# First attention: the value projection of a context tile moves behind the first half of the key projection of the second layer

**Profiler page.** How to read it: one execution, slowest core, us unless ns; L and a number is a source line. 1 busy time by engine, 2 the same in 40 slices (tenths; PEclk the granted TensorE clock), 3 DMA queues, 4 the chain that set the end, 5 groups by cost and what they waited for, 6 DMA issues and landing times. The chain is left out here.

```text
span 846.2 us, 16470 instructions
## 1 busy us (share of the span) xinstructions
PE 775.2 (92%) x6160; PEld 573.4 (68%) x6160; DVE 567.2 (67%) x976; ACT 363.2 (43%) x710; POOL 317.5 (38%) x246
## 2 busy tenths in 40 slices
PE   6899999999988998789989999999999999999895
PEld 3676677677674556567767767767777677677683
DVE  4787777769662675684684774864955946837866
ACT  6646555574643322353353343243343433533321
POOL 2744653555351331543352352433423423513010
PEclk9999999999999999989999999999999999999996
DMA  7522202201115310021210310210300301100002
GB/s 287 174 81 75 72 9 68 74 29 45 50 51 139 113 50 21 1 75 50 101 51 1 99 50 0 99 50 0 134 14 30 119 0 50 50 0 26 1 1 101
DMA packets 35412, 51.65 MB, mean 61 GB/s; under 512 B 5676, under 2 KB 17964, under 8 KB 35380
## 3 DMA queue, kind: packets, MB, share of 16 engines
q1 hardware_dynamic: 35235, 50.93, 18.4%
q10 hardware_dynamic: 144, 0.29, 0.1%
HBM read 40.73 MB, written 10.49 MB: 61 GB/s over the span
## 5 line engine op out<-in xcount | busy, mean ns | idle before, releaser
L1243 POOL TENSOR_TENSOR g_qsw<-g_qsw,att_sinq 128x512 f32<-128x512 f32 x64 | 82.5, 1293 | 190.1 <-ACT g_qsw L1161 190.1
L87 PE MATMUL att_a_ps<-att_xTh,att_wql 128*128 128x512 f32 x256 | 106.5, 416 | 15.7 <-DVE g_qcos L1292 11.1
L1161 ACT ACTIVATE g_qsw<-att_a_ps 64x512 f32<-64x512 f32 x128 | 75.8, 592 | 97.6 <-PE att_a_ps L87 80.4
L1292 DVE TENSOR_TENSOR g_qcos<-att_a_ps,att_cosq 128x512 f32<-128x512 f32 x64 | 44.1, 689 | 85.9 <-ACT g_qsw L1161 85.8
L87 PE MATMUL att_a_ps<-att_xTh,att_wqh 128*128 128x512 f32 x256 | 100.4, 392 | 0.0
L87 PE MATMUL att_a_ps<-att_xTl,att_wqh 128*128 128x512 f32 x256 | 100.4, 392 | 0.0
L87 PE MATMUL att_a_ps<-g_woh,g_ol 128*128 128x512 f32 x224 | 90.6, 404 | 0.0
L87 PE MATMUL att_a_ps<-g_woh,g_oh 128*128 128x512 f32 x224 | 88.7, 396 | 0.0
L87 PE MATMUL att_a_ps<-g_wol,g_oh 128*128 128x512 f32 x224 | 88.3, 394 | 0.0
L1179 ACT ACTIVATE g_oh<-g_o_ps 128x256 fp32r<-128x256 f32 x128 | 42.1, 381 | 98.0 <-PE g_o_ps L1467 97.7
L1350 DVE SCALAR_TENSOR_TENSOR all_x_all<-att_a_ps,all_small,all_x_all 128x512 f32<-128x512 f32 x64 | 47.9, 749 | 50.9 <-PE att_a_ps L87 50.9
(11 more groups left out here) (185 smaller groups left out, 1674.6 us busy)
## 6 DMA issues: line engine op xcount, KB each, us to landing
att_wq_land<-in_wq SPq DMA_DIRECT2D x8, 1024.0 KB, 7.0
att_wo_land<-in_wo SPq DMA_DIRECT2D x8, 1024.0 KB, 5.2
k_scratch<-a_krot SPq DMA_DIRECT2D x8, 512.0 KB, 2.6
v_scratch<-a_vrow SPq DMA_DIRECT2D x8, 512.0 KB, 3.6
att_kT<-k_scratch SPq DMA_DIRECT2D x8, 512.0 KB, 5.0
att_vr<-v_scratch SPq DMA_DIRECT2D x8, 512.0 KB, 3.3
a_ctx_t<-in_ctx SPq DMA_DIRECT2D x8, 256.0 KB, 3.7
a_land<-in_wk SPq DMA_DIRECT2D x8, 256.0 KB, 3.9
```

What stands on the lines that cost most here:

```text
L87: last = pe.matmul(out, w, m, start=(k == 0 and n == 0), stop=(k == k_steps - 1 and n == 2))
L1161: act.activation(qsw[h:h + 64, i % 2], bank("q", i, first)[64 - h:128 - h, :], ACT.Copy)\
L1243: pool.tensor_tensor(t, t, sinq[:].rearrange("p (o q) -> p o q", o=1).broadcast_to([P, D // SEQ, SEQ]), ALU.mult).then_inc(s["qsin"], 1)
L1292: dve.tensor_tensor(qcos[:, i % 2].rearrange(per_seq, q=SEQ), bank("q", i, first)[:].rearrange(per_seq, q=SEQ), cosq[:].rearrange("p (o q) ...
```

**Starting point.**

| | us |
|---|---|
| median of 3 runs | 847.52 (847.06 to 847.94) |
| profiled execution, its own time | 848.11 |
| its span | 846.2 |
| TensorE busy | 775.2 (92%) |
| VectorE busy | 567.2 (67%) |
| ScalarE busy | 363.2 (43%) |
| GpSimd busy | 317.5 (38%) |

**Computes.**

```python
q = _pointwise(Wq, bq, x); k = _pointwise(Wk, bk, cond); v = _pointwise(Wv, bv, cond)   # layer 0
dots = jnp.einsum('bhdt,bhdtw->bhtw', qh, k_win) * scale
attn = jax.nn.softmax(dots, axis=-1)
out = jnp.einsum('bhtw,bhdtw->bhdt', attn, v_win)
...
k = (key @ wk)...; v = (value @ wv)...                                                  # layer 1, of the same context
```

**Change tried.** In every turn but the first (`before` is true there), `project_v` and its wait for the gather move from ahead of the first half of the key projection to behind it, ahead of the turning of the softmax. The first turn keeps its order.

```diff
                 score(p, 0)
-                after(pe, s["att"], 2 * p - 1)
-                project_v(p)
                 if not before:
+                    project_v(p)
                     pe.wait_ge(s["ctx_lo"], KT)
                 pe.wait_ge(s["wlo"], p + 1)
                 after(pe, s["v0_ev"], p)
                 k_proj(p, 0).then_inc(s["k0"], 1)
+                if before:
+                    pe.wait_ge(s["att"], 2 * p - 1)
+                    project_v(p)
                 pe.wait_ge(s["limited"], 2 * p + 1)
                 if before:
                     turn(p - 1, 1)
```

**After the run.** Change in run time: -1.6%.

| | before | after |
|---|---|---|
| median, us | 847.73 (4 runs, 847.06 to 848.12) | 833.96 (4 runs, 832.48 to 835.2) |
| profiled execution, its own time, us | 848.11 | 833.03 |
| its span, us | 846.2 | 831.2 |
| TensorE busy, us | 775.2 | 766.5 |
| mean granted clock of the span | 0.973 | 0.979 |

The change makes the kernel faster: the ratio is 0.9838, 95% interval 0.9817 to 0.9858, or 13.8 us.

The account below looks back on a forecast made before the run. The prediction took TensorE to set the pace in the context-tile loop, busy nearly all of a 28.3 us turn. Its sum was 847.5 - 7.6 (turns) - 0.4 (low-clock stretches) = 839.5 us, likely between 834.5 and 843.0 us.

Parts of the forecast that it names:

- The value projection's wait for VectorE's gather is TensorE's one large wait, and the key projection can fill it.: Context-tile loop: TensorE waits 9.3 us in seven waits for the gather; the key projection's first half fits into this wait.
- About 1.0 us a turn at full clock and 1.2 us in the others come back, 7.6 us in all.: Context-tile loop, seven turns: four full-clock turns gain 1.0 us each, three with lower clock 1.2 us each, 7.6 us together.
- The part held back: ScalarE in each turn: the moved value bias delays the copies by some 0.3 us, so not all of 1.33 us returns.
- Less idle time may spare some low-clock stretches; 0.4 us for that.: TensorE's clock: shorter idle time may spare some low-clock stretches, one costing about 1.5 us; 0.4 us counted in all.
- The value path may become the wait.: Value path before the value turn: seven turns each lose the 1.3 us won and 0.3 us more, 849.6 us; slower: 0.02.

**Why the forecast had the direction right and the size wrong.**

The forecast was 839.5 us, in a range of 834.5 to 843.0; measured were 833.96, so 13.8 us of gain stand where 8.0 were expected. The main cause of the measured gain is that TensorE no longer stands idle for 1.3 us a turn between the scores and the value projection, and this pays twice: in the wait itself and in the clock behind it. From the first to the last gather of the loop the kernel before takes 210.66 us. With useless matmuls in the idle time, the turn being as long as a full-clock turn of the kernel before (28.25 us), it takes 202.80 us: 7.9 us less, with no low clock left in it (median time 842.16 us against 847.04). With the change it takes 194.32 us: 8.5 us more come from the wait leaving the chain. Of the 7.9 us, 6.2 us (4 x 1.56) are shown to hang on this idle time; 1.6 us are a fifth low-clock stretch at another wait, whose going stays open.

- *The value projection's wait for VectorE's gather is TensorE's one large wait, and the key projection can fill it.* Right. The wait of 9.3 us in seven turns is gone, and with the wait put back ahead of the key projection, all else in the new order, the kernel took 848.94 us, no faster than before.
- *About 1.0 us a turn at full clock and 1.2 us in the others come back, 7.6 us in all.* Right in kind, a little low. Full-clock turns went from 28.26 us to 27.07, which is 1.2 us, and the sum is 8.5 us. The forecast also counted four turns at full clock and three at the lower one; it was three and four, which moves its sum by 0.2 us only. The part held back was over-sized: TensorE's wait for ScalarE's value copy grew from 0.23 to 0.44 us a turn, by 0.2 and not 0.3 us.
- *Less idle time may spare some low-clock stretches; 0.4 us for that.* This is the term that failed: it measured 6.2 us for the four stretches behind this wait, and 7.9 us for all five that left the stage. The profile before had it: every other turn with a mean granted clock of 0.94, a value projection of 1.70 us instead of 1.12 behind the wait, and a price of about 1.5 us each. What wasn't drawn from them is that the clock fell behind this very wait in four turns (from 47, 105, 163 and 221 us), so that the stretches were to be priced as its consequence: 4 x 1.56 = 6.2 us. That they are its consequence is shown both ways: with the idle time filled or gone there were none of these stretches, and with the wait put back in the new order there were four again. A fifth stretch, 1.6 us, at 248 us, stood behind another wait, for GpSimd. That wait is as long after the change (2.46 us) and met the full clock; but so it did with the gather's wait put back (2.47 us), so this part of the gain can't be put down to the change, and its cause stays open.
- *The value path may become the wait.* It became the next wait, but only by the 0.2 us above. The new order brings this by itself: with the gather's wait put back it was 3.0 us in seven turns too, against 1.4 us before.
- *Nothing was forecast for the stages behind.* They gave 1.7 us back. At the start of the second layer's attention TensorE is idle for 1.68 us before and after; only after does the clock fall behind it, at 314 us. This isn't a price of the gain: it fell there too with the gather's wait put back (from 331 us), where nothing was gained. So 16.3 us won in the first attention, with 0.4 us ahead of it, came to 15.0 us in the span of the profiled executions and 13.8 us in the medians.

The Trainium skill, TensorE: Matmul & The Clock Gate, "HAM oscillation — how this bites in real kernels", tells of a kernel whose waits between groups of matmuls halve the clock again each time. The traces agree in kind, with the difference that the clock here fell in every second turn (0.57 in the windows from 105 and 163 us, 1.00 in those from 76 and 134), and that keeping the matmuls coming took 7.9 us off the loop without any wait being shortened. The Trainium skill, TensorE: Matmul & The Clock Gate, "What's actually happening", says that one kernel can run different numbers of matmuls at the low clock at its start, from one execution to the next. The runs here show a like spread over the whole kernel: the mean granted clock of the kernel before lay between 0.968 and 0.977 in 19 executions, its time between 845.05 and 851.89 us. So a single low-clock stretch, as that behind the idle time of 1.68 us or that at 248 us, may be in one trace of a kernel and not in the next; which of them are can't be told from one trace each.

What stays open is which idle time meets the low clock. Its length alone doesn't say: in the kernel before the clock fell behind waits of 1.46, 1.33, 1.33 and 1.22 us and not behind 1.31, 1.33 and 1.33 us. With the wait put back in the new order it fell in other turns (from 47, 105, 136 and 194 us); with only a quarter of the key projection's half ahead of the wait, and 0.3 to 0.6 us of idle time left, it fell once in seven. No run separated the length of the idle time from its place and from what goes ahead of it.

**What to carry to other kernels.**

Where TensorE waits once a turn and the matmuls behind the wait are slower in some turns, the wait costs twice: its own length, and the low clock behind it. Read the granted clock in windows of a few microseconds around each wait before a change is priced, and count the low stretches that begin right behind the wait that goes. Even a wait that can't be shortened can be worth filling with matmuls of no use. And single low-clock stretches at waits that the change does not touch come and go between the traces of related kernels, here by about 1.6 us each: they belong in the range of a forecast, and a comparison of two traces should name them apart from what the change does.

**What was not expected of the hardware.**

- Five useless matmuls a turn, 35 in all, made the kernel before faster: 847.04 to 842.16 us.
- Behind an idle time of 1.2 to 1.5 us, with 2.0 us of small score matmuls ahead of it, the clock fell from 2.4 to 1.2 GHz in four of seven turns, at a price of 1.56 us each. With three matmuls of the key projection ahead of 0.3 to 0.6 us of idle time it fell in one of seven, and with the idle time filled or gone in none.
- At the low clock, the 512-column matmuls of the key projection and of the second layer's query projection start 0.43 us apart, and 0.23 us apart at full clock.
